# A vision tower's expert recurrence and gated recurrence, each begun on the first part of its inputs; the projection and the last stage reordered

## What was changed

- Expert recurrence: only the masks of the first two images are made ahead of the recurrence; those of images 2 to 11 are made before step 0's first cell update, the rest two lanes at a time after steps 1 to 8. Priming PSUM and the first bias copies move into the first block, priming from 32 matmuls to a few wide ones. Step 0 leaves out the products with the zero state.
- The projection moves into the recurrence's block, without a barrier between them. The output bias is added by one bfloat16 product of 48 rows (three parts) instead of a float32 one. The next stage's weights are turned, scaled and split by TensorE and copied by ScalarE; VectorE's part of that (`recurrent_low`) goes. The ranges of tokens become 16, 16 and 5.
- Gated recurrence: the inputs come in pieces of 5, 16 and 16 steps; the recurrence starts after the first, and what the n gate takes from the input is made 4 steps at a time, all threads and the bias at once, in ten chunks instead of twelve wide ones. The copy for the attention windows is done window by window.
- Last stage: hidden blocks go by spans of rows, all 9 experts of one span first; outputs go by pairs of tiles with both halves of the experts, with the later hidden blocks laid between them. The last rows leave on two queues.

```diff
+def place(q):
+    return (q + 1) % G
+
+def put_biases(act, g):
+    nc.scalar.copy(ps[:, g * EG:(g + 1) * EG, 0:G * N].rearrange("p e (q n) -> p e q n", q=G),
+                   bias[:, g * EG:(g + 1) * EG, :].unsqueeze(3).to_broadcast([P, EG, G, N])).then_inc(s_bias[g], 1)
...
             for n, (at, wd) in enumerate(SPANS):
                 act.wait_ge(S["idx_mm"], 3 + n + 1)
                 nc.scalar.copy(*spread(1, n)).then_inc(S["idx"], 1)
-            for n, (at, wd) in enumerate(SPANS):
-                act.wait_ge(S["mt_tp"], n + 1)
-                nc.scalar.copy(mt[:, at:at + wd], ps[0:KE, (0, 1, 2)[n], 0:wd]).then_inc(S["mt"], 1)
+            act.wait_ge(S["primed"], 1)
+            act.wait_ge(S["idx"], 6)
+            for g in range(2):
+                put_biases(act, g)
...
             nc.gpsimd.memset(bo[:], 0.0).then_inc(S["bo0"], 1)
...
+            pe.wait_ge(S["x_hi"], 1)
+
+            def prime(bank, at, start):
+                return nc.tensor.matmul(ps[:, bank, at:G * N], ident16[:], x_hi[:, 0:G * N - at], start=start, stop=False, skip_group_check=True)
+
+            prime(3, 0, True)
             pe.wait_ge(S["topf"], 1)
-            pe.wait_ge(S["bo0"], 2)
             for k in range(2):
                 for t in range(TILES):
-                    last = nc.tensor.matmul(ps[:, (0, 4)[k] + t // 4, (t % 4) * P:(t % 4) * P + P], topf[:, t, k:k + 1].to_broadcast([P, P]), ident16[:], start=True, stop=True)
+                    last = nc.tensor.matmul(ps[:, (0, 4)[k] + t // 4, (t % 4) * P:(t % 4) * P + P], topf[:, t, k:k + 1].to_broadcast([P, P]), ident16[:],
+                                            start=(t % 4 == 0), stop=False, skip_group_check=True)
+                    if t == TILES - 1:
+                        last = prime((0, 4)[k] + 2, 2 * P, False)
                     if t % 4 == 3 or t == TILES - 1:
                         last.then_inc(S["idx_mm"], 1)
-            pe.wait_ge(S["pack"], 1)
-            pe.wait_ge(S["idx"], 6)
-            for t in range(TILES):
-                last = nc.tensor.transpose(ps[0:KE, t // 4, (t % 4) * P:(t % 4) * P + P], pack[:, t, :], ident[:, :])
-                if t % 4 == 3 or t == TILES - 1:
-                    last.then_inc(S["mt_tp"], 1)
+            prime(7, 0, True).then_inc(S["primed"], 1)
 
...
                 v.wait_ge(S["idx_mm"], n + 1)
                 nc.vector.tensor_copy(*spread(0, n)).then_inc(S["idx"], 1)
+            v.wait_ge(S["iota16"], 1)
+            for k in range(2):
+                nc.vector.tensor_tensor(pack[:, :, :, 8 * k:8 * k + 8], iota16[:, :].unsqueeze(1).unsqueeze(1).to_broadcast([P, TILES, 3, 8]),
+                                        topf[:, :, k:k + 1].unsqueeze(2).to_broadcast([P, TILES, 3, 8]), ALU.is_equal).then_inc(S["pack"], 1)
             v.wait_ge(S["idx"], 6)
             for k in range(2):
-                for e in range(EXPERTS):
-                    ins = nc.vector.tensor_scalar(mask[:, k * EXPERTS + e, :], idx[:, k, :], float(e), None, ALU.is_equal)
-            c.chain(S["mask"], ins)
+                nc.vector.tensor_tensor(mask[:, k * EXPERTS:(k + 1) * EXPERTS, 0:2 * TOK], idx[:, k, 0:2 * TOK].unsqueeze(1).to_broadcast([P, EXPERTS, 2 * TOK]),
+                                        iota16[:, :].unsqueeze(2).to_broadcast([P, EXPERTS, 2 * TOK]), ALU.is_equal).then_inc(S["mask0"], 1)
             v.wait_ge(S["e1"], 1)
             c.chain(S["v"], nc.vector.tensor_scalar(e1[:, :, 2], e1[:, :, 1], 1.0, None, ALU.add))
             c.chain(S["v"], nc.vector.reciprocal(share[:, :, 0], e1[:, :, 2]))
...
     halves = (early, later)
...
+            def lanes_turned(n):
+                for t in range(4 * n, min(4 * n + 4, TILES)):
+                    last = nc.tensor.matmul(ps[0:3 * KE, n, (t % 4) * P:(t % 4) * P + P], pack[:, t, :, :].rearrange("p r j -> p (r j)"), identb[:], start=True, stop=True)
+                last.then_inc(S["mt_tp"], 1)
+
...
+            def recurrent_weights(n):
+                for k in range(4):
+                    last = nc.tensor.matmul(ps[:, recurrent_bank(n), k * P:(k + 1) * P], tw.raw[:, 4 * n + k, :], diag[:, n // 3, :], start=(k == 0), stop=False, skip_group_check=True)
+                last.then_inc(S["gru_tp"], 1)
+
+            def recurrent_rest(n):
+                pe.wait_ge(S["gru_hi"], n + 1)
+                hi = (tw.wi_hi, tw.wh_hi)[n // 3][:, n % 3 * 4:n % 3 * 4 + 4, :]
+                nc.tensor.matmul(ps[:, recurrent_bank(n), :], minus[:], hi.rearrange("p n j -> p (n j)"), start=False, stop=True, skip_group_check=True).then_inc(S["gru_rest"], 1)
...
+            def project(m):
+                dst = ps[:, m % 2, 0:width(m)]
+                if m >= 2:
+                    pe.wait_ge(S["yt_sb"], m - 1)
+                nc.tensor.matmul(dst, bo48[:, m % 2, :], by_slot(mt[:, 0:NTOK], m).rearrange("p s b -> p b s"), start=True, stop=False)
+                for x, wgt in ((0, wo_hi), (0, wo_lo), (1, wo_hi)):
+                    pe.wait_ge(S["masked"], 2 * m + x + 1)
+                    for e in range(EXPERTS):
+                        last = nc.tensor.matmul(dst, wgt[:, e, :], lanes(m, x)[:, :, e, :], start=False, stop=(x == 1 and e == EXPERTS - 1))
+                last.then_inc(S["yt"], 1)
...
+            step(0, 0, first=True)
+            step(1, 1)
+            with pe.Fori(0, IMGS // STEPS - 1) as i:
                 for s in range(STEPS):
-                    step(i * STEPS + s, s)
+                    step((i + 1) * STEPS + s, s)
+            pe.wait_ge(s_tanh[0], IMGS + 1)
+            for n in range(3):
+                lanes_turned(n)
+            pe.wait_ge(S["gru_diag"], 3)
+            recurrent_weights(0)
+            pe.wait_ge(s_tanh[1], IMGS + 1)
+            for n in range(1, 5):
+                recurrent_weights(n)
+            pe.wait_ge(S["mt"], 3)
+            recurrent_weights(5)
+            for m in range(parts):
+                project(m)
+                if m < 2:
...
+            def lanes_evacuated():
+                for n, (at, wd) in enumerate(SPANS):
+                    act.wait_ge(S["mt_tp"], n + 1)
+                    nc.scalar.copy(mt[:, at:at + wd], ps[0:3 * KE, n, 0:wd]).then_inc(S["mt"], 1)
...
+            def recurrent_low(n):
+                act.wait_ge(S["gru_rest"], n + 1)
+                nc.scalar.copy(half_of((tw.wi_lo, tw.wh_lo), n), bank(n)).then_inc(S["gru_lo"], 1)
...
-                put_biases(g)
-            with act.Fori(0, IMGS // STEPS) as i:
+            act.wait_ge(S["gru_w"], 32)
+            nc.scalar.activation(later[:].rearrange("p s x e n -> p (s x e n)")[:, 0:24 * P], gru, ACT.Abs, accum_out=top).then_inc(S["gru_sum"], 1)
+            with act.Fori(0, IMGS // STEPS - 1) as i:
                 for s in range(STEPS):
                     step(i * STEPS + s)
+            step(IMGS - 2)
...
+            def lane_masks(lanes, cols, done):
+                for j in lanes:
+                    nc.vector.tensor_scalar(mask[:, j, cols], idx[:, j // EXPERTS, cols], float(j % EXPERTS), None, ALU.is_equal).then_inc(done, 1)
...
-            v.wait_ge(S["masked"], 2)
-            for s in range(STEPS):
-                v.wait_ge(s_kept[s], 32)
-            with v.Fori(0, IMGS // STEPS - 1) as i:
+            lane_masks(range(KE), NEAR, S["mask1"])
+            v.wait_ge(S["cells"], 2)
+            for n in range(AHEAD):
+                s = n % STEPS
+                cell_step(n, 0)
+                mask_inputs(1, 1 - s, slice((n + 1) * TOK, (n + 2) * TOK))
+                state_step(n, s, 0, kept=n >= STEPS)
+                cell_step(n, 1)
+                if n == 0:
+                    v.wait_ge(S["mask1"], KE)
+                mask_inputs(0, s, slice((n + 2) * TOK, (n + 3) * TOK))
+                state_step(n, s, 1, kept=n >= STEPS)
+                if n >= 1 and 2 * n <= KE:
+                    lane_masks(range(2 * n - 2, 2 * n), FAR, S["mask2"])
+                if n == 3:
+                    recurrent_scale()
+            v.wait_ge(S["mask2"], KE)
+            with v.Fori(AHEAD // STEPS, IMGS // STEPS - 1) as i:
                 for s in range(STEPS):
                     n = i * STEPS + s
                     cell_step(n, 0)
...
-            def recurrent_low():
-                for x, (hi, lo) in enumerate(((tw.wi_hi, tw.wi_lo), (tw.wh_hi, tw.wh_lo))):
-                    v.wait_ge(S["gru_hi"], x + 1)
-                    nc.vector.scalar_tensor_tensor(out=lo.rearrange("p n j -> p (n j)"), in0=gru[:, x * 12 * P:(x + 1) * 12 * P], scalar=tw.scale[:, x:x + 1],
-                                                   in1=hi.rearrange("p n j -> p (n j)"), op0=ALU.mult, op1=ALU.subtract).then_inc(S["gru_lo"], 1)
...
-            def new_input(bank, m, k):
-                t0, t1 = CHUNKS[m]
-                w, dst = 3 * k + 2, ps[:, bank, 0:(t1 - t0) * B]
-                for i, (wgt, x) in enumerate(((tw.wi_hi, x_hi), (tw.wi_lo, x_hi), (tw.wi_hi, x_lo))):
```

(159 more changed lines are left out.)

525 lines of the change are left out of this document (265 added, 260 removed).

## What the kernel has to compute

```python
# L0_ffn: 8 LSTM experts, 2 choices per token, recurrent over the images (S = 32), batched over the 37 tokens
logits = flat_x @ router_w + router_b
top_vals, top_idx = jax.lax.top_k(logits, 2)
mask = (top_idx.T[:, None, :] == jnp.arange(E)[None, :, None])
expert_x = mask[..., None] * flat_x                      # masked tokens enter as zeros
gates = xt @ Wi + h @ Wh + b                              # per image, h and c start at zero
c = sigmoid(f) * c + sigmoid(i) * tanh(g);  h = sigmoid(o) * tanh(c);  ys = h @ Wo + bo
y = einsum('ken,nk,keno->no', mask, rw, out)

# L1_attn: 4 threads, a GRU over the 37 tokens (batched over the images) beside windowed attention
x = x + positions
gru_out = gru_all_threads(x, ...)                         # r, z, n gates; 37 steps one after the other
attn_out = softmax(q k / sqrt(D), window of 5 to 8 tokens) v
out = layer_norm(w_mix @ [layer_norm(w_beat @ [gru_out, attn_out] + x)] + x)

# L1_ffn: 8 ReLU experts and a shared one, 2 choices per token
h1 = relu(x @ w1 + b1);  eo = h1 @ w2 + b2;  y = einsum('te,teh->th', combine, eo) + shared
```

## Where the time went without the edit

| | |
|---|---|
| time, median of 3 runs (lowest, highest) | 715.43 us (715.22, 715.51) |
| the profiled execution's own time | 715.34 us |
| its span | 713.5 us |
| busy: PE, PE loads, DVE, ACT, POOL | 591.2, 508.1, 489.4, 395.9, 35.6 us |
| expert recurrence, products with the input, 3072 | 120.3 us, 200 ns each, overlapping |
| expert recurrence, products with the state, 2048 and 1024 | 80.3 and 45.6 us |
| its copy of the biases into PSUM, 66 on ACT | 1148 ns each |

### Profiler output for the unedited kernel

The page is one execution under the profiler, slowest core; times in us unless marked ns, Lnnn a source line. Parts: engine busy times, 40 slices in busy tenths (PEclk is TensorE's granted clock), DMA queues, the critical chain, the costliest instruction groups (busy, mean ns, idle before and its releaser), DMA issues. The chain is left out here.

```text
span 713.5 us, 24891 instructions
## 1 busy us (share of the span) xinstructions
PE 591.2 (83%) x10749; PEld 508.1 (71%) x10749; DVE 489.4 (69%) x1402; ACT 395.9 (55%) x684; POOL 35.6 (5%) x38
## 2 busy tenths in 40 slices
PE   0887673856999999999997898579999989747996
PEld 0575451445999999999997576457888879744475
DVE  1324468766788888888888787627777776876157
ACT  1220468633788888888888422356666662642520
POOL 0000000020000000000000100211001110041000
PEclk9998976865999999999999799679999997985999
DMA  9800130030111111111111300200000000002001
GB/s 226 267 2 1 48 119 16 1 91 1 36 43 42 51 42 44 50 42 51 42 42 51 99 1 1 57 1 3 3 3 2 4 3 2 0 1 72 1 1 34
DMA packets 37142, 28.53 MB, mean 40 GB/s; under 512 B 3654, under 2 KB 34110, under 8 KB 37086
## 3 DMA queue, kind: packets, MB, share of 16 engines
q1 hardware_dynamic: 33460, 25.68, 12.4%
q10 hardware_dynamic: 3626, 2.07, 1.2%
HBM read 16.07 MB, written 1.96 MB: 25 GB/s over the span
## 5 line engine op out<-in xcount | busy, mean ns | idle before, releaser
L1121 PE MATMUL moe_ps<-moe_xm,expert_halves 128*128 128x74 f16 x3072 | 120.3, 200 | 1.3 <-ACT moe_ps L1148 1.3
L1121 PEld LDWEIGHTS moe_ps<-moe_xm,expert_halves 128*128 128x128 f16 x3072 | 113.3, 99 | 1.5 <-ACT moe_ps L1148 1.5
L1154 ACT ACTIVATE moe_gates<-moe_ps,expert_scale 128x1184 f32<-128x1184 f32 x64 | 79.9, 1249 | 22.2 <-PE moe_ps L1134 22.2
L1128 PE MATMUL moe_ps<-moe_state,expert_halves 128*128 128x74 f16 x2048 | 80.3, 197 | 0.0
L1148 ACT COPY moe_ps<-expert_bias 128x1184 f32<-128x1184 f32 x66 | 75.7, 1148 | 3.8 <-PE moe_ps L1139 1.8
L1128 PEld LDWEIGHTS moe_ps<-moe_state,expert_halves 128*128 128x128 f16 x2048 | 74.1, 98 | 0.0
L1182 DVE SCALAR_TENSOR_TENSOR moe_terms<-moe_gates 128x592 f32<-128x592 f32 x64 | 49.6, 776 | 15.0 <-ACT moe_gates L1154 8.9
L1134 PE MATMUL moe_ps<-moe_state,expert_halves 128*128 128x74 f16 x1024 | 45.6, 197 | 0.0
L1579 PEld LDWEIGHTS thr_ps<-thr_h_hi,expert_halves 128*128 128x128 f16 x864 | 28.1, 96 | 16.1 <-DVE thr_h_hi L1823 15.1
L1191 DVE SCALAR_TENSOR_TENSOR moe_hf<-moe_gates 128x296 f32<-128x296 f32 x64 | 29.9, 468 | 14.0 <-ACT moe_gates L1159 14.0
L1134 PEld LDWEIGHTS moe_ps<-moe_state,expert_halves 128*128 128x128 f16 x1024 | 39.2, 98 | 0.0
(11 more groups left out here) (381 smaller groups left out, 1307.6 us busy)
## 6 DMA issues: line engine op xcount, KB each, us to landing
hs<-moe_state SPq DMA_DIRECT2D x32, 148.0 KB, 2.2
moe_later<-moe_state SPq DMA_DIRECT2D x32, 148.0 KB, 2.2
front_region<-in_x_dram SPq DMA_DIRECT2D x6, 576.0 KB, 11.1
gates_f<-in_L_ffn_Wi_dram SPq DMA_DIRECT2D x1, 2048.0 KB, 20.0
gates_f<-in_L_ffn_Wh_dram SPq DMA_DIRECT2D x1, 2048.0 KB, 21.7
rel_pos_scores<-front_second SPq DMA_DIRECT2D x2, 528.0 KB, 3.0
front_second<-rel_pos_scores SPq DMA_DIRECT2D x8, 128.0 KB, 2.7
ffn_w<-in_L_ffn_w_dram ACTq DMA_DIRECT2D x2, 512.0 KB
```

Of the source, the lines that this page charges most:

```text
L1121: nc.tensor.matmul(dst, wgt[0][:, ex, q, :], rhs[k], start=False, stop=False, skip_group_check=True)
L1128: nc.tensor.matmul(dst, wgt[1][:, ex, q, :], state[:, 1 - s, 0, ex, :], start=False, stop=False, skip_group_check=True)
L1154: nc.scalar.activation(gates[:, g, :, 0:G, :].rearrange("p e q n -> p e (q n)"), ps[:, g * EG:(g + 1) * EG, 0:G * N], ACT.Tanh, scale=scal ...
```

## Measured

Run time went down by 3.6%.

| | before | after |
|---|---|---|
| median of 4 runs (lowest, highest) | 715.33 us (715.19, 715.51) | 689.62 us (688.45, 691.28) |
| ratio | | 0.9642, 95% interval 0.9621 to 0.9663 |
| span of the profiled execution | 713.5 us | 688.3 us |
| busy: PE, DVE, ACT, POOL | 591.2, 489.4, 395.9, 35.6 us | 576.5, 485.2, 395.9, 42.5 us |

The kernel is 25.7 us faster. The changed kernel was not run again there; against those medians its 689.62 us would be 18 to 23 us less.

The account below looks back on a forecast made before the run. Bounds: preparation at stage starts, TensorE in the expert recurrence, VectorE's sums at the last stage's tail. Terms of 10, 7, 16 and 3 us sum to 36, less 2 for collisions, copies and narrower products: 681 us, range 671 to 692.

Parts of the forecast that it names:

- expert recurrence: Fewer masks and earlier preparation before the expert recurrence, plus a lighter step 0: together 10 us.
- the gated recurrence's steps: Between the gated recurrence's steps: 2 us taken off for collisions, window copies and narrower input products.
- last stage: At the last stage, output passes and VectorE's sums overlap throughout and TensorE becomes the bound: 3 us.
- Gated recurrence, start: Starting the gated recurrence on five steps' inputs: first tanh 12 us forward, first step 4 to 5 us shorter, 16 us.
- The first step: Gated recurrence's first step, before the second tanh: 4 to 5 us shorter by starting on five steps' inputs.
- the start 7 us sooner: Expert recurrence begins 7 us sooner, with two images' masks (estimated 0.9 us) and the rest done earlier.
- Step 0 without its state products: In the expert recurrence, step 0 without its 96 state products saves another 3 to 4 us.
- VectorE had room: In the expert recurrence, the later masks land on VectorE, which has some room in a step; no size given.
- Projection: Projection: cheaper bias product on TensorE, VectorE becomes the bound; without the barrier and VectorE's weight halves, 7 us.
- The way to the other side: Gated recurrence's 37 steps each a microsecond longer, extra masks delay expert steps, half the start gains lost: about 722 us; slower 0.04.

## Afterwards

### Why the forecast held, and which of its steps did not

The forecast was 681 us with a range of 671 to 692 and a clear gain; 689.6 us was measured, in the range but near its upper end. The gain is 25.7 us where 34 were forecast. Three of its terms were mis-sized (expert recurrence, the gated recurrence's steps, last stage), and one came near its number for the wrong reason. That the time fell inside the range owes something to luck: the last stage gave 2.9 us more than was counted for it, and without that surplus the time would have been about 692.5 us, just outside.

**The main cause.** The kernel is faster above all because the gated recurrence starts sooner after its stage begins, and more than half of what its first tanh gained (12.1 us) comes from two GpSimd operations that no longer run beside VectorE's low halves (the parts of the inputs that the high halves leave over), not from starting on part of the inputs: with them moved in the kernel before and nothing else, the first tanh came 6.5 us earlier, and the partial start is worth 3.8 us. By the traces this start gave 14.7 us of the 25.2 us by which the span shrank (12.1 up to the first tanh, 2.6 in the first step), the projection 7.3, the last stage 5.9 and the expert recurrence 3.4, with 0.6 from the stretch ahead of the change; the later steps of the gated recurrence (5.8) and the stretch behind them (0.9) took 6.7 back.

**Gated recurrence, start (forecast 16 us, measured 14.7).** The forecast put all of it down to starting on five steps' inputs: 12 us up to the first tanh and 4 to 5 in the first step. Up to the first tanh 12.1 us were measured, the right size. With that part alone undone, the first tanh came 11.9 us into the stage against 8.1 with it and 20.2 in the kernel before: the partial start is worth 3.8 us of the 12.1. The larger part was there to be read in the row on which the forecast rested: four low halves took 5.54 us on VectorE, while each of the operations of the same kind and width just before them took 0.7 or less. In the kernel before, two GpSimd operations (1.36 and 2.87 us) ran beside them. With only those moved behind the low halves, the low halves took 1.58 us and the first tanh came 6.5 us earlier. In the changed kernel the larger of the two runs at 449.25, when the low halves that the start needs are long done, and the other is gone. The forecast read a held operation as VectorE's work. The Trainium skill's page "SBUF — State Buffer", section "Who interferes with whom", says that VectorE and GpSimd share a pair of ports as an exclusive lock, and that a VectorE instruction with two inputs in SBUF contends with a GpSimd instruction that reads SBUF; by that rule the trace agrees, 5.54 us against 1.58.

The rest of the 6.5 us is the clock of TensorE. It had nothing to do during the low halves, and its products for the first step then ran at a granted clock of 0.50 and 0.73, the lower of its two levels for most of the time. With TensorE kept at work through the wait, the low halves still took 5.70 us, the clock stayed at 1.00 and the first tanh came 3.3 us earlier. The remaining 2 us or so of the 12.1 were not taken apart; that the parts add up is assumed, as one was tried in the changed kernel and the others in the kernel before.

The first step gave 2.6 us where 4 to 5 were forecast, and not by the partial start: with that undone it took 6.92 us against 6.90 with it. The forecast had also misread the steps behind it as about 4.5 us apart; in the kernel before they are 3.0 to 3.8 apart. The rows show that TensorE's eight products for the shift row (1.94 us from 473.90) lay in that step before and lie behind it now (from 457.10). What that gives was not tried alone.

**Gated recurrence, steps (2 us taken off for collisions, 6.7 lost).** The named causes, window copies and narrow input products between the steps, were there; the largest loss in a single step was not among them. GpSimd's second sum of 2.89 us moved from the gap behind the first step, where the kernel before had it, into the fourth step. There it held the state's high half for 2.90 us instead of 0.29, and the step took 5.67 us. Without that sum it took 3.41. Four steps with a chunk of narrow products took 3.83 us against 3.25 for the corresponding steps before, 2.3 us together; with 8 of the 16 products left out they took 3.58, so at least 0.25 us of the 0.58 are products. The 0.9 us behind the last step lie where the kernels do not differ.

**Expert recurrence (forecast 10 us, measured 3.4).** The forecast expected the start 7 us sooner because most of the masks' 6.1 us go. They were the wait before, and for two images they took 1.84 us (0.9 was estimated), but the block waits for the slowest engine. The new chain for the output bias, six GpSimd operations that end at 166.45 and three small transfers behind them, took the masks' place: the first product came 2.5 us earlier, not 7. With only the transfers moved out of the block it came 2.9 us earlier still. The chain was also slow in its first three operations, beside VectorE's comparisons for the masks: 0.85, 0.80 and 1.07 us, where the first took 0.47 in the kernel before and the same cast and subtraction take 0.39 and 0.66 once the masks are done. Step 0 without its state products gave 3.0 us more, as forecast. Then 2.0 us were lost inside the recurrence, where the forecast said that VectorE had room. The gates' tanh operations, 3.31 us apart before, come 3.4 to 4.0 us apart in places between 177 and 242 us. Half of the loss (1.05 us, in two intervals of 4.03 and 3.64) is not the masks' alone: it lies behind step 3, where seven small operations for the next stage's scale stand on VectorE between the masks and the cell's terms.

```profile
201.85 0.61 DVE L1337 TENSOR_SCALAR moe_mask<-moe_idx 128x740 f16<-128x740 f16 x2
202.37 0.14 DVE L1361 TENSOR_SCALAR gru_scale<-gru_scale 128x1 f32<-128x1 f32 x1
202.55 0.15 DVE L1362 TENSOR_SCALAR moe_bits<-gru_scale 128x1 uint32<-128x1 uint32 x1
202.74 0.15 DVE L1363 TENSOR_SCALAR moe_bits<-moe_bits 128x1 uint32<-128x1 uint32 x1
202.93 0.34 DVE L1365 TENSOR_SCALAR gru_scale<-moe_bits 128x1 f32<-128x1 f32 x4
203.18 0.76 DVE L1341 SCALAR_TENSOR_TENSOR moe_terms<-moe_gates 128x592 f32<-128x592 f32 x1
```

In the other lengthened steps, most of which make masks (0.61 us for two lanes), the intervals are 0.1 to 0.3 us longer. This part is read from the two traces and was not tried alone.

**Projection (forecast 7 us, measured 7.3).** It was right in size: 1.5 us lie before its first mask and 5.8 behind it. The bias product of a wide part cost 0.58 us where the forecast assumed 0.2, and a memset of 1.80 us on GpSimd held the state's cast for 1.82 us where it otherwise takes 0.32. That the join could have given 1.5 us more is an estimate from these two rows. None of the projection's changes was tried alone.

**Last stage (forecast 3 us, measured 5.9).** The cause was right, sums of VectorE that overlap with TensorE's products, and its size too small. The sums that stood alone for 12.7 us at the end are now 7.0 us of the last chain, 5.7 less. With the old stage put back the stage took 72.7 us against 66.3, and the kernel 694.7 against 689.6.

**The way to the other side.** A slower kernel, of about 722 us, asked for a microsecond more in each of the 37 steps of the gated recurrence. The steps from the second on took 118.1 us against 112.3, 0.17 us each, and 2.2 us of that is one step.

**What stays open.** GpSimd's low halves in the routing block started 4.2 us after their input was there (154.65 to 158.90), without a releaser in the profile, where the kernel before started them 0.1 us after it. The other traces of kernels in the new order show 4.1 to 4.6 us. That delay is most of why the bias chain is late; its cause was not found. And the kernel before spread from 706 to 716 us in the later comparisons, with only one of its executions profiled, at 715.3 us. The readings within single traces do not explain that spread, and they cannot say how much of each reading reaches the total on average: against the later medians the gain is 18 to 23 us and not 25.7.

### What to carry to other kernels

When a VectorE row, a line of the profile, is several times longer per operation than rows of the same kind and width, look at GpSimd in the same stretch before calling it work: moving the GpSimd operation can give as much as splitting the input. Place GpSimd's bulk operations in a gap of VectorE, and look again after every change of order, because an unchanged operation that slid into a recurrence's step cost 2.3 us of its 2.9 there, and can cost TensorE's clock in the next step. And when the longest wait ahead of a barrier is removed, list what each of the other engines still does there; here the three small transfers behind a chain of small operations kept 2.9 us.

### What the runs showed of the hardware

- In three places a GpSimd operation held a VectorE operation for about all its length: low halves of 5.54 us beside 1.36 and 2.87 us of GpSimd (1.58 without them), a state's high half of 2.90 us beside a sum of 2.89 (0.29 without it), and, where the GpSimd operation only wrote, a cast of 1.82 us beside a memset of 1.80 (otherwise 0.32). The held operation is shown as busy, not as waiting. Not every pair does it: in the changed kernel copies from PSUM of 0.69, 0.68 and 0.41 us ran at their usual length beside a GpSimd sum of 2.89 us (from 628.46). The Trainium skill's page "SBUF — State Buffer", section "Who interferes with whom", counts casts among the operations that can take both of VectorE's port pairs and then block fully; the trace agrees.
- In the changed kernel the granted clock stayed at 1.00 behind a stop of 1.96 us on TensorE. With the three bias transfers moved to a later block, the same stop came 2.6 us earlier, and the clock behind it was 0.61 and then 0.54. So the same hold of 2.6 us on VectorE cost 2.3 us in one kernel and 3.8 in the other.
